# Layer-two terms and features as one-pass products of high and low halves, together with new places for splits, copies, counts and gathers

### What is the reference?

```python
def gat_layer(x, adj, W, a_self, a_neigh, b):
    feat = jnp.einsum('nf,hfo->hno', x, W)
    attn_self = jnp.einsum('hno,ho->hn', feat, a_self)
    attn_neigh = jnp.einsum('hno,ho->hn', feat, a_neigh)
    e = attn_self[:, :, None] + attn_neigh[:, None, :]
    e = jax.nn.leaky_relu(e, LRELU_ALPHA)
    e = e + MASK_VAL * (1.0 - adj)[None, :, :]
    alpha = jax.nn.softmax(e, axis=-1)
    out = jnp.einsum('hnm,hmo->hno', alpha, feat) + b[:, None, :]
    out = jnp.transpose(out, (1, 0, 2)).reshape(out.shape[1], -1)
    return jax.nn.elu(out)

def per_graph(x, a):
    h = gat_layer(x, a, W0, a_self0, a_neigh0, b0)     # F_IN = 128
    return gat_layer(h, a, W1, a_self1, a_neigh1, b1)  # F_IN = 512

x = x + vmap(per_graph)(ctx_512, _layernorm(x))
xt = _layernorm(x)
cw = _combine_weights(xt, gate_w)      # softmax, 2 of 4 groups, then 4 of 16 experts
for e in range(16):
    out = out + cw[:, e:e + 1] * (_swiglu(xt @ expert_up_w[e].T) @ expert_down_w[e].T)
out = out + _swiglu(xt @ shared_up_w.T) @ shared_down_w.T
x = x + out
```

### What was edited?

For the space, `w1_split` takes the place of `w_stage`, whose first load moves from the second unit into the last one. A low part of the first weight split waits for its own high part (`first_high`) rather than for the whole piece, and stands 8 tiles behind it rather than 4. The places of the late turns, the softmax, the counts, the entries and the gathers move; the late copies go from ScalarE to VectorE and alternate between two PSUM banks. The Newton iteration goes from 4 rounds to 3.

```diff
@@ -83,7 +83,9 @@
         split = ctx.enter_context(nc.sbuf_tensor("split", [P, 4 * WL], f32r))
-        w_stage = sb("w_stage", [P, 2 * WL])
+        with nc.sbuf_tensor("w_stage", [P, 2 * WL], f32) as w_stage:
+            pass
+        w1_split = sb("w1_split", [P, 2 * WL], f32r)
         at = [0]
@@ -93,13 +95,18 @@
         h_sb = shared_space(NC * H * O).rearrange("p (c m) -> p c m", c=NC)
-        hT = shared_space(KC * N).rearrange("p (c n) -> p c n", c=KC)
+        at[0] += KC * N
+        hT_hi = split[:, at[0] - KC * N:at[0]].rearrange("p (c n) -> p c n", c=KC)
+        hT_lo = split[:, 0:KC * N].rearrange("p (c n) -> p c n", c=KC)
+        w1_hi, w1_lo = [w1_split[:, a:a + KC * H * O].rearrange("p (k m) -> p k m", k=KC) for a in (0, KC * H * O)]
         at[0] = 2 * WL
...
         wa = sb("wa", [P, 1 + KC, 2 * H])
+        wa_hi = sb("wa_hi", [P, KC, 2 * H], f32r)
+        wa_lo = sb("wa_lo", [P, KC, 2 * H], f32r)
         ident = sb("ident", [P, P])
...
@@ -220,7 +227,8 @@
 
-        LATE_AT, SOFTMAX_AT, COUNTS_AT, ENTERS_AT = 2, 9, 13, 18
+        LATE_AT, SOFTMAX_AT, COUNTS_AT, ENTERS_AT = 3, 8, 14, 19
+        GATHER_AT = (28, 28, 29, 30)
 
@@ -243,9 +251,10 @@
         NORM_TURN_AT, NORM_LOGITS_AT = (1, 3, 5, 7), (9, 10)
-        SPLIT_HIGH_AT, SPLIT_LOW_AT = 8, 12
+        SPLIT_HIGH_AT, SPLIT_LOW_AT = 8, 16
+        SHARED_X_AT = (23, 25)
         SPLIT_COLS = [(p, c, min(c + N, b)) for p, (a, b) in enumerate(PIECES) for c in range(a, b, N)]
-        TERMS_AT, TURN_AT, TURNED_AT = 12, 13, (3, 5, 7, 9)
+        TERMS_AT, TURN_AT, TURNED_AT, TURNED_LOW = 12, 13, (1, 3, 5, 7), 6
         FEATURES_AT = ((16, 19, 22, 25), (17, 21, 25, 29))
...
@@ -403,9 +417,10 @@
                         load_context((u + 1) // 2 + 1)
-                    if u == 1 and h == 3:
+                    if u == NU - 1 and h == 2:
+                        sp.wait_ge(prep_done, end_step[NU - 1])
                         load_shared(0)
-                    if u == NU - 1 and h == 3:
+                    if u == NU - 1 and h == 4:
                         sp.wait_ge(e_ready, R * (unit_of[2, 1] + 1))
...
@@ -477,6 +492,14 @@
 
+            W1_LOW_AT = (17, 19, 21, 23)
+
+            def w1_low_part(k):
+
+                pool.wait_ge(w1_high, k + 1)
+                nc.gpsimd.tensor_tensor(w1_lo[:, k, :], w1_sb[:, k, :, :].rearrange("p h o -> p (h o)"), w1_hi[:, k, :].bitcast(f32),
+                                        ALU.subtract).then_inc(w1_low, 1)
+
             def add_residual(p):
@@ -521,7 +544,7 @@
                 p, a, b = SPLIT_COLS[n]
-                pool.wait_ge(hi_ready, p + 1)
+                pool.wait_ge(first_high, n + 1)
                 low = nc.gpsimd.tensor_tensor(split[:, WL + a:WL + b], w_stage[:, a:b], split[:, a:b].bitcast(f32), ALU.subtract)
@@ -544,6 +567,8 @@
                     w1_product(r - 8)
+                if r in W1_LOW_AT:
+                    w1_low_part(W1_LOW_AT.index(r))
                 if r % 8 == 3 and 0 <= (r - 19) // 8 < TILES // 8:
@@ -606,16 +631,16 @@
 
-            for s in range(SS - 4):
+            for s in range(SS):
                 shared_step(s)
-            for g in range(G):
-                pool.wait_ge(xn_out[g], 16)
-            pool.wait_ge(pads_out, 64)
-            pool.wait_ge(tables_ready, 1)
-            for b in range(GATHERS):
-                gather(b, b, b + 1, -1)
-            for s in range(SS - 4, SS):
-                shared_step(s)
+                if s == GATHER_AT[0]:
+                    for g in range(G):
+                        pool.wait_ge(xn_out[g], 16)
+                    pool.wait_ge(pads_out, 128)
+                    pool.wait_ge(tables_ready, 1)
+                for b in range(GATHERS):
+                    if s == GATHER_AT[b]:
+                        gather(b, b, b + 1, -1)
             shared_hidden_low(SS - 1)
@@ -689,7 +714,12 @@
                 act.wait_ge(prep_done, n + 1)
-                nc.scalar.activation(hT[:, k, :], prep_ps, ACT.Copy).then_inc(prep_copied, 1)
+                nc.scalar.activation(hT_hi[:, k, :], prep_ps, ACT.Copy).then_inc(turned_high, 1)
+
+            def w1_high_part(k):
+
+                act.wait_ge(w1_in, 16 * KC)
+                nc.scalar.activation(w1_hi[:, k, :], w1_sb[:, k, :, :].rearrange("p h o -> p (h o)"), ACT.Copy).then_inc(w1_high, 1)
 
@@ -721,9 +751,14 @@
                 act.wait_ge(raw_in[p], 16)
-                high = nc.scalar.activation(split[:, a:b], w_stage[:, a:b], ACT.Copy)
-                if b == PIECES[p][1]:
-                    high.then_inc(hi_ready, 1)
+                nc.scalar.activation(split[:, a:b], w_stage[:, a:b], ACT.Copy).then_inc(first_high, 1)
+
+            def second_split(p):
+                a, b = PIECES[p]
+                if p == 0:
+                    act.wait_ge(mixed, TILES)
+                act.wait_ge(raw_in[p], 32)
+                nc.scalar.activation(split[:, 2 * WL + a:2 * WL + b], w_stage[:, WL + a:WL + b], ACT.Copy).then_inc(hi_ready, 1)
 
@@ -775,6 +810,8 @@
                 u, at = (r - EVAC_LAG) // R + 1, (r - EVAC_LAG) % R
+                if r in (10, 12, 14, 16):
+                    w1_high_part((r - 10) // 2)
                 if 1 <= u < NU:
@@ -787,8 +824,11 @@
                     first_split(r - R * (NU - 1))
-                if r in (TILES - 4, TILES - 3):
-                    shared_x(r - TILES + 4, r - TILES + 4)
+                if r - R * (NU - 1) in SHARED_X_AT:
+                    n = SHARED_X_AT.index(r - R * (NU - 1))
+                    shared_x(n, n)
+                if r == TILES + NC - 1:
+                    second_split(0)
                 if r == 22:
...
@@ -1008,6 +1038,15 @@
 
+            def turned_low(u, k):
+
+                i = [v for v in range(u) if UNITS[v][1] == 1]
+                dve.wait_ge(turned_high, KC * len(i) + k + 1)
+                if u == unit_of[0, 1] and k == 0:
+                    dve.wait_ge(products_ready, 2 * KC)
+                    dve.wait_ge(w1_low, KC)
+                nc.vector.tensor_tensor(hT_lo[:, k, :], prep_ps, hT_hi[:, k, :].bitcast(f32), ALU.subtract).then_inc(prep_copied, 1)
+
             def normal_statistics(g, c):
@@ -1026,7 +1065,7 @@
                 then(nc.vector.tensor_scalar(y.bitcast(i32), bits, -1.0, float(0x5f3759df), ALU.mult, ALU.add))
-                for _ in range(4):
+                for _ in range(3):
                     w = newton[:, 1, a:b]
@@ -1065,7 +1104,7 @@
                     reciprocal_step((r - 8) // NC)
-                if r % 8 == 2 and 0 <= (r - 18) // 8 < TILES // 8:
+                if r % 8 == 2 and 0 <= (r - 18) // 8 < TILES // 8 - 1:
                     elu_step((r - 18) // 8)
@@ -1074,6 +1113,13 @@
                     sum_products((r - 21) // 2)
+                if r == 25:
+                    dve.wait_ge(wa1_ready, 2)
+                    then(nc.vector.tensor_copy(wa_hi[:], wa[:, 1:1 + KC, :]))
+                    nc.vector.tensor_tensor(wa_lo[:], wa[:, 1:1 + KC, :], wa_hi[:].bitcast(f32), ALU.subtract).then_inc(wa1_split, 1)
+                u, at = r // R + 1, r % R - TURNED_LOW
+                if u < NU and UNITS[u][1] == 1 and at in TURNED_AT:
+                    turned_low(u, TURNED_AT.index(at))
                 if r == 24:
@@ -1101,10 +1147,24 @@
 
-            for p, (a, b) in enumerate(PIECES):
-                dve.wait_ge(hi_ready, PARTS + p + 1)
+            def second_low(p):
+                a, b = PIECES[p]
+                if p == 0:
+                    dve.wait_ge(lo_ready, PARTS)
+                dve.wait_ge(hi_ready, p + 1)
                 nc.vector.tensor_tensor(split[:, 3 * WL + a:3 * WL + b], w_stage[:, WL + a:WL + b],
                                         split[:, 2 * WL + a:2 * WL + b].bitcast(f32), ALU.subtract).then_inc(lo_ready, 1)
+
+            second_low(0)
+            for n in range(NC):
+                if n == 2:
+                    elu_step(TILES // 8 - 1)
+                dve.wait_ge(late_turned, n + 1)
+                if n == 0:
+                    dve.wait_ge(xn_out[LATE[0]], 16)
+                nc.vector.tensor_copy(tile_T(LATE[0] * NC + n), f_ps[:, n % 2, :].rearrange("p (k q) -> p k q", k=KC)).then_inc(late_copied, 1)
+            second_low(1)
+            second_low(2)
             for c in range(NC):
@@ -1244,7 +1304,7 @@
                 a, b = PIECES[p]
-                dve.wait_ge(hi_ready, count_before + p + 1)
+                dve.wait_ge(hi_ready, count_before - PARTS + p + 1)
                 nc.vector.tensor_tensor(split[:, bass.ds((i * 2 + 1) * WL + a, b - a)], w_stage[:, bass.ds(i * WL + a, b - a)],
@@ -1372,13 +1432,15 @@
                     else:
-                        pe.wait_ge(wa1_ready, 2)
+                        pe.wait_ge(wa1_split, 1)
                     bank_free(n)
...
                 else:
-                    done = nc.tensor.matmul(bank, wa[:, 1 + k, :], hT[:, k, :], start=(k == 0), stop=(k == KC - 1))
```

(32 more changed lines are left out.)

### What does the profiler show before the change?

How to read it: one execution, slowest core, us unless ns; L and a number is a source line. 1 busy time by engine, 2 the same in 40 slices (tenths; PEclk the granted TensorE clock), 3 DMA queues, 4 the chain that set the end, 5 groups by cost and what they waited for, 6 DMA issues and landing times.

```text
span 1283.6 us, 25955 instructions
## 1 busy us (share of the span) xinstructions
PE 1217.3 (95%) x7721; PEld 1092.5 (85%) x7722; DVE 787.4 (61%) x1678; ACT 576.5 (45%) x1310; POOL 661.9 (52%) x789
## 2 busy tenths in 40 slices
PE   4989999999999988999799989999999999999996
PEld 1978898798888888999698979999999899999886
DVE  5888699878977766403978415443544544544652
ACT  2466677567666654434233333332333333333431
POOL 3665467446454546145354544554554545555663
PEclk9989999999999975799899989999999999999999
DMA  7313122211221130601011136654555755565643
GB/s 195 102 42 105 33 68 84 67 35 42 68 67 42 45 119 7 237 9 25 11 24 17 35 77 177 149 138 80 108 131 131 210 142 139 147 147 139 143 82 67
DMA packets 50110, 118.35 MB, mean 92 GB/s; under 512 B 10736, under 2 KB 11248, under 8 KB 50032
## 3 DMA queue, kind: packets, MB, share of 16 engines
q0 software_dynamic: 18832, 43.26, 18.2%
q1 hardware_dynamic: 31200, 74.10, 17.6%
HBM read 85.23 MB, written 32.11 MB: 91 GB/s over the span
## 4 chain that ended last, share of the span: by engine, by line
PE 65%; DMA 11%; DVE 9%; issue 7%; POOL 4%; ACT 2%; DVEq 1%; POOLq 0%; SPq 0%; ACTq 0%
PE o_ps L1347 15%; DMA out_rows<-t_sb,sidx 10%; PE tr_ps L1332 8%; PE o_ps L1520 5%; PE o_ps L1521 5%; PE o_ps L1522 5%; PE f_ps L1403 4%; PE f_ps L1535 4%; PE f_ps L1537 3%; PE f_ps L1536 3%; PE f_ps L1545 2%; DVE attention L979 1%; PE tr_ps L1507 1%; PE tr_ps L1520 1%; PE tr_ps L1521 1%
## 5 line engine op out<-in xcount | busy, mean ns | idle before, releaser
L468 POOL TENSOR_SCALAR attention<-attention,mx 128x512 f32<-128x512 f32 x256 | 187.9, 737 | 175.0 <-DVE mx L979 172.8
L1520 PE MATMUL o_ps<-split,xT_hi 128*128 (+1 forms) x720 | 242.2, 336 | 3.1 <-DVE xT_lo L1258 3.1
L1521 PE MATMUL o_ps<-split,xT_hi 128*128 (+1 forms) x720 | 234.3, 325 | 0.0
L1522 PE MATMUL o_ps<-split,xT_lo 128*128 (+1 forms) x720 | 233.2, 324 | 0.0
L669 ACT ACTIVATE attention<-tr_ps 128x512 f32<-128x512 f32 x256 | 152.8, 602 | 157.8 <-PE tr_ps L1332 156.2
L606 POOL DMA_INDIRECT out_rows<-t_sb,sidx x72 | 126.4, 1755 | 166.1 <-DVE t_sb L1272 95.9
L968 DVE SCALAR_TENSOR_TENSOR f_ps<-f_ps,scol,t_sb 128x512 f32<-128x512 f32 x256 | 181.0, 753 | 20.1 <-ACT f_ps L662 13.6
L1332 PE MATMUL tr_ps<-ident,attention 128*128 128x128 f32 x1024 | 170.2, 293 | 17.9 <-POOL attention L468 16.8
L1347 PEld LDWEIGHTS o_ps<-attention 128*128 128x128 f32 x1024 | 141.7, 209 | 28.1 <-issue 26.3
L1347 PEld LDWEIGHTS o_ps<-feat_even,attention 128*128 128x128 f32 x1024 | 135.9, 204 | 18.8 <-issue 17.8
L1254 DVE TENSOR_TENSOR hid<-sg,o_ps 128x352 f32<-128x352 f32 x73 | 37.9, 519 | 185.4 <-ACT sg L805 184.6
(11 more groups left out here) (237 smaller groups left out, 2149.6 us busy)
## 6 DMA issues: line engine op xcount, KB each, us to landing
w_stage<-in_experts SPq DMA_DIRECT2D x36, 704.0 KB, 5.7
t_sb<-t_rows SPq DMA_DIRECT2D x64, 256.0 KB, 3.2
w_stage<-in_experts SPq DMA_DIRECT2D x18, 768.0 KB, 7.2
x_sb<-in_x SPq DMA_DIRECT2D x4, 1024.0 KB, 7.0
out_rows<-x_sb SPq DMA_DIRECT2D x4, 1024.0 KB, 5.6
xn_rows<-x_sb SPq DMA_DIRECT2D x4, 1024.0 KB, 4.7
out_rows<-t_sb POOLq DMA_DIRECT2D x16, 256.0 KB, 4.0
out_rows<-t_sb,sidx POOLq DMA_INDIRECT x72, 4.8
```

Source lines behind the costliest of these rows:

```text
L468: nc.gpsimd.tensor_scalar(ring[:, r % RING, :], ring[:, r % RING, :], -1.0, mx[:, r % RING:r % RING + 1], ALU.mult, ALU.add).then_inc(shif ...
L1520: nc.tensor.matmul(bank, xT_hi[:, i, k, :], hi, start=(k == 0), stop=False)
L1521: nc.tensor.matmul(bank, xT_hi[:, i, k, :], lo, start=False, stop=False)
L1522: last = nc.tensor.matmul(bank, xT_lo[:, i, k, :], hi, start=False, stop=(k == KC - 1))
```

### How long did it take before?

| | before |
|---|---|
| median of 3 (lowest, highest) | 1277.47 us (1272.87, 1278.17) |
| profiled execution: its own time, its span | 1285.38 us, 1283.6 us |
| mean granted TensorE clock in it | 0.963 of full speed |
| PE busy | 1217.3 us (95%) |
| DVE, POOL, ACT busy | 787.4, 661.9, 576.5 us |
| chain that ended last | PE 65%, DMA 11%, DVE 9%, issue 7% |

### Faster or slower?

The edit saved 3.2% of the run time.

| | before | after |
|---|---|---|
| median (lowest, highest) of 4 | 1277.82 us (1272.87, 1278.84) | 1234.96 us (1232.63, 1239.29) |
| ratio after / before, 95% interval | | 0.9676 (0.9636 to 0.9716) |
| profiled execution: its own time, its span | 1285.38 us, 1283.6 us | 1236.98 us, 1235.3 us |
| mean granted TensorE clock in it | 0.963 | 0.982 |
| PE busy | 1217.3 us (95%) | 1182.8 us (96%) |

The kernel is 42.9 us faster by the medians. The two profiled spans differ by 48.3 us, since the profiled execution of before was itself 7.6 us above its median and that of after 2.0 us; what follows from traces belongs to this pair of executions.

What follows compares the result with a forecast made beforehand. TensorE was taken to bound the tile pipeline, busy nearly all the time while making layer two's features. Gains of 8 + 20 + 7 + 3 = 38 us gave 1239 us, between 1218 and 1264.

Steps and rivals of the forecast that it cites:

- The products: Layer two's feature and term products on TensorE: three one-pass products replace each f32 product, 14 us less, counted as 8 us.
- The last unit: Last unit of tiles: GpSimd's wait for ScalarE's high parts should go, counted as 20 of 39 us lost.
- The late turns: Late turns with two PSUM banks: their gain was included in the 20 us, with no size of its own.
- The softmax and the counts: Shared steps: softmax two steps nearer the late logits, against the counts' 8.3 us wait for routing; perhaps 7 us saved.
- The gathers: Gathers spread over three steps: some 3 us saved.
- The rival end: Turned blocks: TensorE idles at all 16, clock falls, later load starves the last unit; 1287 us, chance of slower 0.08.

### Why the prediction held, and where its terms missed

The main cause of the 42.9 us is threefold, and each part was measured by undoing it alone in the changed kernel, which as a whole stands at a ratio of 0.9676: with the f32 products back the ratio was 0.9810 (1.3% worse), with the weight split's old place and wait 0.9799 (1.2%), with the softmax's old place 0.9747 (0.7%). These sum to 3.3%, and the whole change is 3.2%. Each of these differences has an interval of about 0.8% to either side, so the closeness of the sum is partly luck, the order of the first two is not settled, and the softmax's part is not clear of noise by the times alone: it rests on the wait and the 10 us in the traces, below.

**The time and its range.** Forecast were 1239 us and 1218 to 1264; measured were 1234.96 us. The sum was 8 for the products, 20 for the last unit, 7 for the softmax and 3 for the gathers, 38 us, 4.9 us short of the measured gain.

**The products, counted as 8 us: right in mechanism, too small.** TensorE does set the pace while it makes layer two's features. A tile with a feature product went from 2.14 us to 1.98 us and a pair of term products from 1.82 to 1.47 us, so 64 x 0.16 + 8 x 0.35 = 13 us of TensorE time went. The forecast had cut its 14 us down to 8 for slow first products and for VectorE's 16 added subtractions. What was left at tile 222 was 11.4 us. With the products alone undone, the way from tile 30 to tile 222 took 350.9 us, as against 335.4 in the changed kernel and 346.8 before: the products save 15.5 us, and splitting the operands, with the turned blocks' new places, costs 4.1 us. Of that cost 2.8 us are waits of TensorE for VectorE to free the shared PSUM bank. With the products undone the last unit also took 3.6 us more, though none of layer two's features are made there: the stretch at the lower clock that begins there behind some narrow products (last section) lasted six tiles. It lasted four in the changed kernel and two with the softmax alone put back, whose code is the same there, so that part is not shown to be the products'. The Trainium skill, page "FP8 and Floating Point Precision", section "TensorE Precision Notes", counts four passes for a true FP32 product, high and low halves in all pairs. The change keeps three of them; the trace has 0.69 us for three products in a row, 0.23 us each, against 0.86 us for one f32 product, 0.80 rather than three quarters; a whole group in the changed kernel takes 0.78 us.

**The last unit, counted as 20 us: the cause right, the size partly luck.** In the kernel before, GpSimd's low part of the first piece stood at the tile at which ScalarE makes that piece's last high part. GpSimd's work on a tile comes ahead of ScalarE's, so each such wait (22.4 us in three) used up its lead, TensorE ran out of tiles, and behind the gap its clock was at the lower level. TensorE's three gaps in the kernel before, and the stretches behind them (us, busy PE, PEld, DVE, ACT, POOL, granted clock, DMA share, GB/s):

```profile
465.32 1.12 PE L1332 MATMUL tr_ps<-ident,attention 128*128 128x128 f32 x4 [2.65 <-POOL attention L468]
481.83 0.70 PE L1332 MATMUL tr_ps<-ident,attention 128*128 128x128 f32 x4 [2.13 <-POOL attention L468]
497.40 1.11 PE L1332 MATMUL tr_ps<-ident,attention 128*128 128x128 f32 x4 [2.77 <-POOL attention L468]
```

```profile
466.00:478.00 12.00, 12.00 (x61) 12.00 (x60) 6.08 (x15) 5.35 (x12) 5.22 (x6) 0.50 0.07 24
482.00:492.00 10.00, 10.00 (x52) 10.00 (x52) 4.93 (x12) 5.91 (x13) 6.57 (x8) 0.52 0.03 9
498.00:512.00 14.00, 14.00 (x71) 14.00 (x70) 11.26 (x33) 6.59 (x14) 9.59 (x11) 0.50 0.01 1
```

The first fall had begun ahead of its gap, at the narrow products of the last section; the other two came behind their gaps. The unit went from 79.1 to 58.7 us: PE idled 6.0 us less and the mean clock rose from 0.72 to 0.91. Moving the low parts by four tiles in the old kernel, with nothing else but one wait to keep the order, took the unit to 59.7 us (62.0 us in a second trace with the same code there) and the kernel from 1280.93 to 1265.3 us. So the place alone gives 17 to 19 of the 20 us: the old wait for the whole piece was still there in that run and came to 4.7 us. What the finer semaphore would give alone was not measured. The forecast had taken 20 of the 39 us lost there because VectorE and GpSimd would then limit the unit. That step failed, as TensorE stayed the limit: it was busy for 57.1 of the 58.7 us, VectorE for 49.4 and GpSimd for 41.9. The late turns, counted within the 20 us, gave nothing. So the nearness of 20 to the 20.4 us measured is partly luck.

**The late turns, counted within those 20 us: nothing.** The stretch behind the tiles is 22.0 us before and after. Two banks let two turns go out at once, but then PE waits 3.4 us for the first copy (2.4 us before), since VectorE, which now copies, first waits 2.5 us for ScalarE's second weight split and spends 1.6 us on its low half:

```profile
489.88 1.63 DVE L1155 TENSOR_TENSOR split<-w_stage,split 128x1408 fp32r<-128x1408 f32 x1 [2.48 <-ACT split L761]
491.43 1.28 DVE L1165 COPY x_sb<-f_ps 128x512 f32<-128x512 f32 x2
```

That is read from the timeline of VectorE in the changed kernel alone; another order was not tried. The stretch varies with what comes before it: 18.5 us in the changed kernel with the split's old place, whose tiles ended late, and 25.8 us in the old kernel with the split's new place, whose tiles ended early; with the softmax alone put back, code that is the same up to there took 24.8 us. So it absorbs part of what the tiles gain, and what the move of the copies does to it stays open.

**The softmax and the counts, counted as 7 us: right in mechanism, too small.** The forecast read the 8.3 us wait and took most of it. The gap also left TensorE at a clock of 0.70 over that step, so the step went from 17.0 to 6.3 us, 10.7 us. The move shows in VectorE's wait for the exponentials, first before, then after:

```profile
DVE rtot L1122 <- ACT score L868: 22.9, 1, 22.9
DVE rtot L1182 <- ACT score L898: 10.3, 1, 10.3
```

With the exponentials two shared steps later again, VectorE waited 22.9 us for them, the counts 7.1 us for VectorE, and the trace lost 10.1 us. In the old kernel, whose split had its new place already, the same move of two steps, with the late logits and counts left where they were, also removed the counts' wait and took the ratio from 0.9883 to 0.9802; shifting those by one step was not needed for it.

**The gathers, counted as 3 us: as read, but not tested alone.** The hidden turn of step 28 came 4.6 us earlier, and 1.1 us of that were gone at step 32: 3.5 us. The Newton round that was dropped and the moved loads were not tried alone either.

**The rival end.** The slower end was to come from TensorE idling at each of the 16 turned blocks, with a lower clock behind, and from the later weight load starving the last unit. Idling came at 5 of the 16, 2.8 us in all, with the clock at 1.00 in the four stretches that hold them, and neither ScalarE nor GpSimd shows a wait for the later load or its high parts in the last unit. The rival was real in kind, but a small part of the size feared.

### What carries over to other kernels?

When one engine is meant to run ahead of another, check where an added side job makes the leading engine wait for the one behind it: a wait of 22 us on GpSimd, which is not the bottleneck, cost TensorE 17 to 19 us, by the two traces of the old kernel in which that job stood four tiles later, because each wait used up the lead and the gaps were paid again in clock. Before rebuilding the arithmetic, try the constant that places such a job: two numbers in the old kernel, the tile of the low parts and the step of the exponentials, gave 2.0% of the 3.2%. A shared buffer that a second engine now frees is a new wait; here it was a small one, 2.8 us over 16 blocks.

### What did the runs show of the hardware?

The clock also fell where TensorE did not idle. Timeline of PE in the changed kernel, around the logits of an early graph:

```profile
444.71 1.86 PE L1476 MATMUL f_ps<-gate_sb,x_sb 128*128 128x16 f32 x16
446.42 1.08 PE L1407 MATMUL o_ps<-attention 128*128 128x65 f32 x8
447.34 0.61 PE L1392 MATMUL tr_ps<-ident,attention 128*128 128x128 f32 x4
447.78 1.86 PE L1476 MATMUL f_ps<-gate_sb,x_sb 128*128 128x16 f32 x16
449.49 1.94 PE L1407 MATMUL o_ps<-attention 128*128 128x65 f32 x8
451.23 1.06 PE L1392 MATMUL tr_ps<-ident,attention 128*128 128x128 f32 x4
...
459.44 1.16 PE L1407 MATMUL o_ps<-attention 128*128 128x65 f32 x8
460.43 0.60 PE L1392 MATMUL tr_ps<-ident,attention 128*128 128x128 f32 x4
```

Up to 449.5 us there is no gap, but two runs of 16 records of products only 16 columns wide; from then to about 460 us the same mix takes 1.8 to 1.9 us instead of 1.0, and a tile 2.45 us instead of 1.28. The granted clock is 1.00 from 436.0 to 449.4 us, 0.50 in the stretch behind, and 1.00 again from 460.9:

```profile
449.60:459.40 9.80, 9.80 (x49) 9.80 (x49) 5.01 (x12) 5.44 (x13) 4.23 (x5) 0.50 0.28 106
```

By estimate, 9.8 us at half the clock lose 4.9 us and the unit's 58.7 us at 0.91 lose 5.3 us, so this is most of what is left of the low clock in the last unit. The Trainium skill, page "TensorE: Matmul & The Clock Gate", section "What's actually happening", has two levels, 1.2 and 2.4 GHz; the trace agrees, with 2.45 and 1.28 us for the same work. The other early graph's logits, at 273.6 and 276.6 us, are followed by the same fall (0.53 from 278.5 to 285.0 us), and in the last unit it comes behind them in all seven traces, for two to six tiles where no gap follows. That the narrow products are the cause is still argued from their place alone; no run took them away.
